# The first tile in its own arrays, the first part of x in one load from another queue, and the second tile split in halves

## The chip, the cores and the metric

The kernel runs on one core of a Trainium2 chip. The metric is the device time of one execution in microseconds (us). Before the change it is 747.11 us, the median of three runs that lie between 745.62 and 747.36.

## The reference, cut to what matters

```python
# x: (8192, 128) f32, adj: (8192, 8192) f32 (about one entry in a thousand is not zero), W: (128,)
hidden = x * W
y = adj @ hidden
x = _layernorm(x + y, axis=-1)     # (v - mean) / sqrt(var + 1e-5), over the 128 features
```

The large part is the product of an 8192 x 8192 matrix with an 8192 x 128 one. The matrix is 256 MiB in HBM and is read once.

## The kernel before

**Tiling.** The output rows are cut into 16 groups of 512 rows, and the inner dimension into 16 parts of 512. So there are 256 tiles of the matrix, each 128 partitions x 4 chunks x 512 columns (1 MiB; one chunk is 128 x 512, 2 KiB in each partition), laid out in HBM by the host so that a tile is one contiguous block (`adj_l`). The function `tile_order` says which tile comes when: the first four groups are worked through together, so that each part of x serves four tiles in a row; from tile 64 on each group is worked through alone.

**Products.** Each float32 operand is split in two: ScalarE copies it into a rounded type (`x_hi`, `a_hi`), VectorE subtracts that from the original (`x_lo`, `a_lo`). TensorE adds three products for each chunk into `sums`: `x_hi` with `a_hi`, `x_lo` with `a_hi`, `x_hi` with `a_lo`. A tile has 12 matmuls of 512 columns. In `products` (L353 to L370) the eight that read `a_hi` come first, after a wait for `hi_made` (L360), and the four that read `a_lo` last, after a wait for `lo_made` (L366). Where the tile brings a new part of x, `x_lo_made` is waited for ahead of them all (L359).

**The first tile is special.** SyncE issues its four chunks one by one, and between them the four chunks of the first part of x (L158 to L160), each with its own semaphore. ScalarE (L218 to L222), VectorE (L298 to L304) and TensorE (L381 to L388) go through it chunk by chunk, so that the first product starts before the whole tile is there. The second tile (t = 1) is already treated like all others: one load of 1 MiB (L164), one ScalarE instruction (L193), one VectorE instruction (L258).

**Order and queues.** All loads and stores are issued by SyncE (SP) on one queue, in program order: first tile, then tiles 1 to 7 without a wait, with a part of x (256 KiB, L152) after tiles 2 and 6, and so on after every fourth tile up to tile 58. From tile 8 on a load waits until VectorE has finished with the buffer (eight buffers in `raw`, L163). There are four buffers for the split tiles (L192), so ScalarE may be at most four tiles ahead of TensorE. ScalarE and VectorE work strictly in tile order. After each group there are sums to copy, turn, add to x and normalise; these lie beside the products of later tiles, and only the last group's work stands behind the last product. The order is written out by hand by offsets in tiles (`TURN_AFTER` to `STORE_AFTER`).

**Counts.** The semaphores `hi_made` and `lo_made` count instructions, four for the first tile and one for each other (`split_of`, L73), and `x_hi_made` and `x_lo_made` count four for the first part of x and one for each other (`part_of`, L76).

Of the kernel before, what the change touches and what calls it, by code (L numbers as in the profile page):

```python
# [5 lines left out]
F32 = mybir.dt.float32  # L6
F32R = mybir.dt.float32r
ALU = mybir.AluOpType
# [5 lines left out]
RAW = 8  # L14
# [19 lines left out]
def tile_order(groups, per_group):  # L34


    first = [(g, k) for k in range(per_group) for g in range(TOGETHER)]
    return first + [(g, k) for g in range(TOGETHER, groups) for k in range(per_group)]
# [9 lines left out]
    return bases  # L48


def resnorm_program(nc, x, adj, consts, out):

    PARTS, _, _, F = x.shape
    TILES = adj.shape[0]
    GROUPS = TILES // PARTS
    BLOCKS = ROWS // P
    LAST = GROUPS - 1
# [12 lines left out]
        return k if g == 0 else None  # L70


    def split_of(t):  # L73
        return t + CHUNKS

    def part_of(k):  # L76
        return k + CHUNKS

    with ExitStack() as ctx:  # L79
        def sb(name, shape, dt=F32):  # L80
# [2 lines left out]
        def sem(name):  # L83
            return ctx.enter_context(nc.semaphore(name))
# [27 lines left out]
        turned = ctx.enter_context(nc.psum_tensor("turned", [P, 2, BLOCKS, F], F32))  # L112

        consts_loaded = sem("consts_loaded")
        x_chunk_loaded = [sem(f"x_chunk_loaded{c}") for c in range(CHUNKS)]
        x_loaded = [sem(f"x_loaded{i}") for i in range(XIN)]
        chunk_loaded = [sem(f"chunk_loaded{c}") for c in range(CHUNKS)]
        tile_loaded = [sem(f"tile_loaded{s}") for s in range(RAW)]
        x_hi_made = sem("x_hi_made")
        x_lo_made = sem("x_lo_made")  # L120
# [26 lines left out]
        @block.sync  # L147
        def _(sp):
            def load_part(k):
                if k >= XIN:  # L150
                    sp.wait_ge(x_lo_made, part_of(k - XIN))
                sp.dma_start(work[:, k % XIN], x[k]).then_inc(x_loaded[k % XIN], 16)  # L152

            def store(g):
                sp.wait_ge(rows_made, (g + 1) * BLOCKS)
                sp.dma_start(out[g], o_sb).then_inc(rows_stored, 16)

            for c in range(CHUNKS):  # L158
                sp.dma_start(work[:, 0, c], x[0, :, c]).then_inc(x_chunk_loaded[c], 16)  # L159
                sp.dma_start(raw[:, 0, c], adj[0, :, c]).then_inc(chunk_loaded[c], 16)  # L160
            for t in range(1, TILES):
                if t >= RAW:
                    sp.wait_ge(lo_made, split_of(t - RAW))  # L163
                sp.dma_start(raw[:, t % RAW], adj[t]).then_inc(tile_loaded[t % RAW], 16)  # L164
                if t == RAW:
                    sp.dma_start(consts_sb[:, :], consts).then_inc(consts_loaded, 16)
                g, k = order[t]
                if g == TOGETHER // 2 and t < TOGETHER * PARTS and k + 1 < PARTS:
                    load_part(k + 1)
                done = at(t, STORE_AFTER)  # L170
                if done is not None:
                    store(done)
            for g in range(LAST):
                if bases[g] - 1 + STORE_AFTER >= TILES:
                    store(g)
            sp.wait_ge(half_made, BLOCKS // 2)
            sp.dma_start(out[LAST, :, 0:BLOCKS // 2], o_sb[:, 0:BLOCKS // 2]).then_inc(rows_stored, 16)
            sp.wait_ge(rows_made, LAST * BLOCKS + BLOCKS // 2)
            sp.dma_start(out[LAST, :, BLOCKS // 2:], o_sb[:, BLOCKS // 2:]).then_inc(rows_stored, 16)
            sp.wait_ge(rows_stored, 16 * (LAST + 2))  # L180

        @block.scalar
        def _(act):
# [5 lines left out]
            def split_tile(t):  # L189
                act.wait_ge(tile_loaded[t % RAW], raw_lap(t))  # L190
                if t >= SPLIT:
                    act.wait_ge(tile_used, t - SPLIT + 1)  # L192
                act.activation(a_hi[:, t % SPLIT], raw[:, t % RAW], ACT.Copy).then_inc(hi_made, 1)  # L193

            def copy_sums(g):
                act.wait_ge(tile_used, max(t for t, (h, _) in enumerate(order) if h == g) + 1)
# [8 lines left out]
            def norm_rows(g, b0, b1):  # L205
# [6 lines left out]
                for b in range(b0, b1):  # L212
                    act.wait_ge(rows_centred, g * BLOCKS + b - b0 + 1)
                    act.activation(o_sb[:, b], o_sb[:, b], ACT.Copy,  # L214
                                   scale=nrstd[:, b:b + 1]).then_inc(rows_made, 1)

            act.activation(root[0:1, 0:1], nc.const_aps.tensor(1.0, (1, 1), F32), ACT.Sqrt)
            for c in range(CHUNKS):  # L218
                act.wait_ge(x_chunk_loaded[c], 16)
                act.activation(x_hi[:, c], work[:, 0, c], ACT.Copy).then_inc(x_hi_made, 1)  # L220
                act.wait_ge(chunk_loaded[c], 16)
                act.activation(a_hi[:, 0, c], raw[:, 0, c], ACT.Copy).then_inc(hi_made, 1)  # L222
            for t in range(1, TILES):
                k = new_part(t)
# [24 lines left out]
        def _(vec):  # L249
# [4 lines left out]
                                  ALU.subtract).then_inc(x_lo_made, 1)  # L254

            def split_tile(t):
                vec.wait_ge(hi_made, split_of(t))
                vec.tensor_tensor(a_lo[:, t % SPLIT], raw[:, t % RAW], a_hi[:, t % SPLIT].bitcast(F32),  # L258
                                  ALU.subtract).then_inc(lo_made, 1)

            def residual(g):

# [32 lines left out]
                vec.scalar_tensor_tensor(out=nrstd[:, :], in0=newton[:, :], scalar=1.5, in1=rstd0[:, :],  # L295
                                         op0=ALU.subtract, op1=ALU.mult).then_inc(factor_made, 1)

            for c in range(CHUNKS):  # L298
                vec.wait_ge(x_hi_made, c + 1)
                vec.tensor_tensor(x_lo[:, c], work[:, 0, c], x_hi[:, c].bitcast(F32),  # L300
                                  ALU.subtract).then_inc(x_lo_made, 1)
                vec.wait_ge(hi_made, c + 1)
                vec.tensor_tensor(a_lo[:, 0, c], raw[:, 0, c], a_hi[:, 0, c].bitcast(F32),  # L303
                                  ALU.subtract).then_inc(lo_made, 1)  # L304
# [47 lines left out]
        def _(pe):  # L352
            def products(t):  # L353
                g, k = order[t]
                bank, slot = g % BANKS, t % SPLIT
                if k == 0 and g >= BANKS:
                    pe.wait_ge(sums_copied, g - BANKS + 1)
                if new_part(t) is not None:
                    pe.wait_ge(x_lo_made, part_of(k))  # L359
                pe.wait_ge(hi_made, split_of(t))  # L360
                for c in range(CHUNKS):
                    pe.matmul(sums[:, bank], x_hi[:, k * CHUNKS + c], a_hi[:, slot, c],  # L362
                              start=(k == 0 and c == 0), stop=False)
                    pe.matmul(sums[:, bank], x_lo[:, k * CHUNKS + c], a_hi[:, slot, c],  # L364
                              start=False, stop=False)
                pe.wait_ge(lo_made, split_of(t))  # L366
                for c in range(CHUNKS):
                    mm = pe.matmul(sums[:, bank], x_hi[:, k * CHUNKS + c], a_lo[:, slot, c],  # L368
                                   start=False, stop=(k == PARTS - 1 and c == CHUNKS - 1))
                mm.then_inc(tile_used, 1)  # L370

            def turn(g):
# [8 lines left out]
            for c in range(CHUNKS):  # L381
                pe.wait_ge(hi_made, c + 1)
                pe.matmul(sums[:, 0], x_hi[:, c], a_hi[:, 0, c], start=(c == 0), stop=False)  # L383
                pe.wait_ge(x_lo_made, c + 1)
                pe.matmul(sums[:, 0], x_lo[:, c], a_hi[:, 0, c], start=False, stop=False)
                pe.wait_ge(lo_made, c + 1)
                mm = pe.matmul(sums[:, 0], x_hi[:, c], a_lo[:, 0, c], start=False, stop=False)
# [37 lines left out]
```

## Time and profile before

| | us |
|---|---|
| median of the runs | 747.11 (745.62 to 747.36) |
| profiled execution | 746.18 |
| its span, first to last instruction | 744.4 |
| TensorE busy | 729.1 (98% of the span) |
| VectorE busy | 633.4 (85%) |
| ScalarE busy | 544.0 (73%) |
| mean DMA rate | 373 GB/s |

The profile is of one execution. Busy times are sums over the instructions of an engine. The chain that ended last is read back from the last instruction, at each step to what released it; 97% of it is TensorE, 1% DMA. The 40 slices are 18.6 us each, so the whole start lies within the first one, and it has to be read in narrower windows.

### The profile page before, as it was taken

The numbers are of one execution on the slowest core, as the hardware profiler recorded it, in microseconds if no ns is written. First come the engines' busy times: TensorE is split into PE (matmuls) and PEld (weight loads), VectorE is DVE, ScalarE is ACT, GpSimd is POOL, SyncE is SP. The second block draws the span as 40 slices with busy tenths as digits, with TensorE's granted clock in tenths as the row PEclk, the third lists the DMA queues.
The fourth block names the chain that finished last, engine by engine and source line by source line (L and its number), as shares of the span: only waits on it lengthen the run. The fifth ranks groups of instructions, "written<-read, shape, count | busy, mean of one in ns | idle before, by whom it ended". The sixth has DMA issues, their size and how long they took to land.

```text
span 744.4 us, 7909 instructions
## 1 busy us (share of the span) xinstructions
PE 729.1 (98%) x3136; PEld 584.4 (79%) x3136; DVE 633.4 (85%) x537; ACT 544.0 (73%) x437; POOL 0.2 (0%) x4
## 2 busy tenths in 40 slices
PE   5999999999999999999999999999999999999996
PEld 3888888888888888888888888888888888888884
DVE  4888998887998989989889798887879888798894
ACT  5777777676787777787787776877767777677772
POOL 0000000000000000000000000000000000000000
PEclk9999999999999999999999999999999999999999
DMA  8999999999999999999999999999999999999940
GB/s 300 418 420 419 419 418 420 420 417 421 422 402 420 367 367 397 363 381 389 375 372 383 356 375 392 355 390 382 391 372 361 374 385 388 388 357 370 381 166 14
DMA packets 42660, 277.40 MB, mean 373 GB/s; under 512 B 4736, under 2 KB 5632, under 8 KB 9984
## 3 DMA queue, kind: packets, MB, share of 16 engines
q1 hardware_dynamic: 42624, 276.91, 94.1%
q8 instruction: 24, 0.39, 0.2%
q14 instruction: 12, 0.10, 0.0%
HBM read 272.70 MB, written 4.19 MB: 372 GB/s over the span
## 4 chain that ended last, share of the span: by engine, by line
PE 97%; DMA 1%; ACT 0%; SPq 0%; DVE 0%; issue 0%; ACTq 0%; DVEq 0%
PE sums L364 32%; PE sums L362 32%; PE sums L368 32%; DMA raw<-adj_l 1%; PE turned L377 1%; ACT a_hi L193 0%; SPq L160 0%; SPq L159 0%; DVE stats L276 0%; DVE work L271 0%; ACT work L210 0%; ACT work L243 0%; PE turned L399 0%; ACTq L79 0%; ACT work L214 0%
## 5 line engine op out<-in xcount | busy, mean ns | idle before, releaser
L258 DVE TENSOR_TENSOR a_lo<-raw,a_hi 128x2048 fp32r<-128x2048 f32 x255 | 576.7, 2287 | 90.8 <-ACT a_hi L193 90.1
L193 ACT ACTIVATE a_hi<-raw 128x2048 fp32r<-128x2048 f32 x255 | 485.3, 1917 | 151.2 <-PE sums L368 125.7
L362 PE MATMUL sums<-a_hi,x_hi 128*128 128x512 f32 x1020 | 404.4, 396 | 2.1 <-ACT a_hi L193 2.1
L364 PE MATMUL sums<-a_hi,x_lo 128*128 128x512 f32 x1020 | 404.5, 397 | 0.0
L368 PE MATMUL sums<-a_lo,x_hi 128*128 128x512 f32 x1020 | 279.1, 395 | 0.0
L362 PEld LDWEIGHTS sums<-a_hi,x_hi 128*128 128x128 f32 x1020 | 191.7, 188 | 48.5 <-ACT a_hi L193 2.7
L364 PEld LDWEIGHTS sums<-a_hi,x_lo 128*128 128x128 f32 x1020 | 191.9, 188 | 46.6
L368 PEld LDWEIGHTS sums<-a_lo,x_hi 128*128 128x128 f32 x1020 | 191.4, 188 | 47.0
L199 ACT ACTIVATE work<-sums,consts_sb 128x512 f32<-128x512 f32 x15 | 10.2, 680 | 29.0 <-PE sums L368 29.0
L210 ACT ACTIVATE work<-work,moments 128x128 f32<-128x128 f32 x62 | 19.7, 391 | 0.8 <-DVE nrstd L295 0.8
L214 ACT ACTIVATE work<-work,nrstd 128x128 f32<-128x128 f32 x62 | 19.8, 392 | 0.0
L271 DVE TENSOR_TENSOR work<-turned,work 128x256 f32<-128x256 f32 x32 | 12.0, 417 | 7.5 <-PE turned L399 7.5
L276 DVE BATCH_NORM_STATS2 stats<-work 128x6 f32<-128x128 f32 x64 | 15.2, 281 | 0.0
L266 DVE TENSOR_TENSOR work<-x_hi,x_lo 128x512 f32<-128x512 f32 x16 | 10.9, 684 | 0.0
L253 DVE TENSOR_TENSOR x_lo<-work,x_hi 128x512 fp32r<-128x512 f32 x15 | 10.3, 684 | 0.0
L186 ACT ACTIVATE x_hi<-work 128x512 fp32r<-128x512 f32 x15 | 9.2, 614 | 0.0
L383 PE MATMUL sums<-a_hi,x_hi 128*128 128x512 f32 x4 | 3.0, 747 | 6.2 <-ACT a_hi L222 6.2
L377 PEld LDWEIGHTS turned<-consts_sb,work 128*128 128x128 f32 x60 | 7.5, 140 | 2.0
L377 PE MATMUL turned<-consts_sb,work 128*128 128x128 f32 x60 | 9.0, 272 | 0.0
L243 ACT ACTIVATE work<-sums,consts_sb 128x256 f32<-128x256 f32 x2 | 0.8, 470 | 9.2 <-PE sums L368 9.2
L383 PEld LDWEIGHTS sums<-a_hi,x_hi 128*128 128x128 f32 x4 | 1.2, 298 | 7.4 <-ACT a_hi L222 7.3
L303 DVE TENSOR_TENSOR a_lo<-raw,a_hi 128x512 fp32r<-128x512 f32 x4 | 2.8, 692 | 4.5 <-ACT a_hi L222 4.5
(24 smaller groups left out, 38.4 us busy)
## 6 DMA issues: line engine op xcount, KB each, us to landing
raw<-adj_l SPq DMA_DIRECT2D x255, 1024.0 KB, 7.7
work<-x_l SPq DMA_DIRECT2D x15, 256.0 KB, 17.2
out_l<-work SPq DMA_DIRECT2D x15, 256.0 KB, 7.9
raw<-adj_l SPq DMA_DIRECT2D x4, 256.0 KB, 4.6
work<-x_l SPq DMA_DIRECT2D x4, 64.0 KB, 3.4
out_l<-work SPq DMA_DIRECT2D x2, 128.0 KB, 1.7
consts_sb<-consts_l SPq DMA_DIRECT2D x1, 64.5 KB, 19.7
```

What stands on the lines that cost most here:

```text
L193: act.activation(a_hi[:, t % SPLIT], raw[:, t % RAW], ACT.Copy).then_inc(hi_made, 1)
L210: act.activation(o_sb[:, b], z[:, b], ACT.Identity, bias=moments[:, b, 0:1], scale=-1.0).then_inc(rows_centred, 1)
L214: act.activation(o_sb[:, b], o_sb[:, b], ACT.Copy, scale=nrstd[:, b:b + 1]).then_inc(rows_made, 1)
L253: vec.tensor_tensor(x_lo[:, cs], work[:, k % XIN], x_hi[:, cs].bitcast(F32), ALU.subtract).then_inc(x_lo_made, 1)
L258: vec.tensor_tensor(a_lo[:, t % SPLIT], raw[:, t % RAW], a_hi[:, t % SPLIT].bitcast(F32), ALU.subtract).then_inc(lo_made, 1)
L266: vec.tensor_tensor(xr, x_hi[:, cs].bitcast(F32), x_lo[:, cs].bitcast(F32), ALU.add).then_inc(residual_made, 1)
L271: vec.tensor_tensor(z[:, bs], turned[:, half, 0:BLOCKS // 2], xr[:, bs], ALU.add).then_inc(z_made, 1)
L276: vec.bn_stats(stats[:, b], z[:, b]).then_inc(stats_made, 1)
L362: pe.matmul(sums[:, bank], x_hi[:, k * CHUNKS + c], a_hi[:, slot, c], start=(k == 0 and c == 0), stop=False)
L364: pe.matmul(sums[:, bank], x_lo[:, k * CHUNKS + c], a_hi[:, slot, c], start=False, stop=False)
L368: mm = pe.matmul(sums[:, bank], x_hi[:, k * CHUNKS + c], a_lo[:, slot, c], start=False, stop=(k == PARTS - 1 and c == CHUNKS - 1))
L377: t = pe.transpose(turned[:, b // (BLOCKS // 2), b % (BLOCKS // 2)], yT[:, b * P:(b + 1) * P], ident)
```

## The change

Two new inputs hold the first tile: `adj0_l` its first chunk, `adj123_l` the other three, each contiguous in HBM. `adj_l` holds tiles 1 to 255. The first tile takes two loads instead of four. The first part of x is one load instead of four; ScalarE issues it, on its own queue, ahead of its table load. ScalarE and VectorE split this part of x in two instructions (chunk 0; chunks 1 to 3) instead of four. The second tile is still one load, but ScalarE and VectorE each make it in two instructions of two chunks, and TensorE's order in it is hi, hi, lo for chunks 0 and 1 and then for chunks 2 and 3. The counts of the semaphores move accordingly. For all tiles from 2 on, `pieces(t)` is one piece and the instructions are those of before.

```diff
+    def pieces(t):
+        n = CHUNKS if t == 0 else 2 if t == 1 else 1
+        return [(slice(i * CHUNKS // n, (i + 1) * CHUNKS // n), split_of(t) - n + i + 1) for i in range(n)]
+
     def split_of(t):
-        return t + CHUNKS
+        return CHUNKS if t == 0 else t + CHUNKS + 1
...
     def part_of(k):
-        return k + CHUNKS
+        return k + 2
...
-            for c in range(CHUNKS):
-                sp.dma_start(work[:, 0, c], x[0, :, c]).then_inc(x_chunk_loaded[c], 16)
-                sp.dma_start(raw[:, 0, c], adj[0, :, c]).then_inc(chunk_loaded[c], 16)
+            sp.dma_start(raw[:, 0, 0], adj0).then_inc(chunk_loaded, 16)
+            sp.dma_start(raw[:, 0, 1:], adj123).then_inc(chunks_loaded, 16)
...
-                act.activation(a_hi[:, t % SPLIT], raw[:, t % RAW], ACT.Copy).then_inc(hi_made, 1)
+                for cs, _ in pieces(t):
+                    act.activation(a_hi[:, t % SPLIT, cs], raw[:, t % RAW, cs], ACT.Copy).then_inc(hi_made, 1)
...
+            act.dma_start(work[:, 0], x[0]).then_inc(x_first_loaded, 16)
             act.activation(root[0:1, 0:1], nc.const_aps.tensor(1.0, (1, 1), F32), ACT.Sqrt)
-            for c in range(CHUNKS):
-                act.wait_ge(x_chunk_loaded[c], 16)
-                act.activation(x_hi[:, c], work[:, 0, c], ACT.Copy).then_inc(x_hi_made, 1)
-                act.wait_ge(chunk_loaded[c], 16)
+            act.wait_ge(x_first_loaded, 16)
+            act.activation(x_hi[:, 0:1], work[:, 0, 0:1], ACT.Copy).then_inc(x_hi_made, 1)
+            act.wait_ge(chunk_loaded, 16)
+            act.activation(a_hi[:, 0, 0], raw[:, 0, 0], ACT.Copy).then_inc(hi_made, 1)
+            act.activation(x_hi[:, 1:CHUNKS], work[:, 0, 1:CHUNKS], ACT.Copy).then_inc(x_hi_made, 1)
+            act.wait_ge(chunks_loaded, 16)
+            for c in range(1, CHUNKS):
                 act.activation(a_hi[:, 0, c], raw[:, 0, c], ACT.Copy).then_inc(hi_made, 1)
...
-                vec.wait_ge(hi_made, split_of(t))
-                vec.tensor_tensor(a_lo[:, t % SPLIT], raw[:, t % RAW], a_hi[:, t % SPLIT].bitcast(F32),
-                                  ALU.subtract).then_inc(lo_made, 1)
+                for cs, made in pieces(t):
+                    vec.wait_ge(hi_made, made)
+                    vec.tensor_tensor(a_lo[:, t % SPLIT, cs], raw[:, t % RAW, cs],
+                                      a_hi[:, t % SPLIT, cs].bitcast(F32), ALU.subtract).then_inc(lo_made, 1)
...
-                pe.wait_ge(x_lo_made, c + 1)
+                pe.wait_ge(x_lo_made, min(c, 1) + 1)
...
-        "adj_l": np.stack([tiles[g, k] for g, k in tile_order(groups, parts)]),
+        "adj0_l": np.ascontiguousarray(tiles[0, 0, :, 0]),
+        "adj123_l": np.ascontiguousarray(tiles[0, 0, :, 1:]),
+        "adj_l": np.stack([tiles[g, k] for g, k in tile_order(groups, parts)[1:]]),
```

VectorE's part for the first tile and TensorE's loop over pieces change in the same way.

## Rows read from the trace of the kernel before

**Rows 1.** The page: busy time of TensorE, and the 40 slices

```profile
PE 729.1 (98%) x3136; PEld 584.4 (79%) x3136; DVE 633.4 (85%) x537; ACT 544.0 (73%) x437; POOL 0.2 (0%) x4
...
GB/s 300 418 420 419 419 418 420 420 417 421 422 402 420 367 367 397 363 381 389 375 372 383 356 375 392 355 390 382 391 372 361 374 385 388 388 357 370 381 166 14
```

**Rows 2.** Waits, 18.7 to 738 us: engine, line, waited for, total, times, longest

```profile
ACT a_hi L193 <- PE sums L368: 125.7, 148, 1.3
...
PE turned L399 <- ACT work L243: 0.7, 1, 0.7
```

**Rows 3.** The chain that ended last, 0 to 20 us: start, duration, what

```profile
4.48 7.84 DMA raw<-adj_l
...
12.34 1.92 ACT a_hi L193
...
14.31 0.79 PE sums L362
15.10 0.43 PE sums L364
...
19.33 0.23 PE sums L364
```

**Rows 4.** Timeline of SyncE's queue from 0 us: start, duration, instruction

```profile
0.73 0.38 SPq L159 DMA_DIRECT2D work<-x_l  x1
1.17 0.42 SPq L160 DMA_DIRECT2D raw<-adj_l  x1
...
4.48 0.91 SPq L164 DMA_DIRECT2D raw<-adj_l  x2
```

**Rows 5.** DMA view, 0 to 15 us in 40 slices of 0.375 us: busy tenths, rate

```profile
DMA  0000154992999995335679999999999999999999
GB/s 0 0 0 0 38 149 157 175 126 51 288 333 320 264 234 206 117 55 102 131 173 320 378 377 437 421 393 481 415 415 437 437 415 421 415 393 415 393 481 431
```

**Rows 6.** Timeline, 0 to 30 us, the first tile: start, duration, instruction [idle before]

```profile
4.92 0.63 ACT L222 ACTIVATE a_hi<-raw 128x512 fp32r<-128x512 f32 x1 [1.91 <-DMA raw<-adj_l]
...
5.60 0.79 PE L383 MATMUL sums<-a_hi,x_hi 128*128 128x512 f32 x1 [5.60 <-ACT a_hi L222]
...
9.88 0.63 ACT L222 ACTIVATE a_hi<-raw 128x512 fp32r<-128x512 f32 x1 [0.59 <-DMA raw<-adj_l]
...
11.59 0.63 PE L387 MATMUL sums<-a_lo,x_hi 128*128 128x512 f32 x1
```

**Rows 7.** The same timeline, tiles 2 to 4 on TensorE, ScalarE and VectorE

```profile
14.83 1.91 ACT L193 ACTIVATE a_hi<-raw 128x2048 fp32r<-128x2048 f32 x1 [0.58 <-DMA raw<-adj_l]
...
17.97 1.92 ACT L193 ACTIVATE a_hi<-raw 128x2048 fp32r<-128x2048 f32 x1 [1.22 <-DMA raw<-adj_l]
18.70 0.19 PEld L362 LDWEIGHTS sums<-a_hi,x_hi 128*128 128x128 f32 x1
...
19.91 2.29 DVE L258 TENSOR_TENSOR a_lo<-raw,a_hi 128x2048 fp32r<-128x2048 f32 x1 [0.85 <-ACT a_hi L193]
...
22.73 4.49 DVE L258 TENSOR_TENSOR a_lo<-raw,a_hi 128x2048 fp32r<-128x2048 f32 x2
...
23.37 0.89 PEld L368 LDWEIGHTS sums<-a_lo,x_hi 128*128 128x128 f32 x4
...
26.17 0.89 PEld L368 LDWEIGHTS sums<-a_lo,x_hi 128*128 128x128 f32 x4
```

**Rows 8.** ScalarE alone, 20 to 50 us, tiles 7 and 11

```profile
28.59 1.92 ACT L193 ACTIVATE a_hi<-raw 128x2048 fp32r<-128x2048 f32 x1 [1.23 <-DMA raw<-adj_l]
...
40.12 1.91 ACT L193 ACTIVATE a_hi<-raw 128x2048 fp32r<-128x2048 f32 x1 [1.91 <-DMA raw<-adj_l]
```

**Rows 9.** Groups by shape, 0 to 40 us: busy, mean ns | idle before

```profile
L303 DVE TENSOR_TENSOR a_lo<-raw,a_hi 128x512 fp32r<-128x512 f32 x4 | 2.8, 692 | 4.5 <-ACT a_hi L222 4.5
L222 ACT ACTIVATE a_hi<-raw 128x512 fp32r<-128x512 f32 x4 | 2.5, 632 | 4.4 <-DMA raw<-adj_l 4.3
...
L220 ACT ACTIVATE x_hi<-work 128x128 fp32r<-128x128 f32 x4 | 1.2, 298 | 0.5 <-DMA work<-x_l 0.5
```

More of the change, by code:

```diff
@@ L48, in norm_bases, with resnorm_program @@
     return bases
-def resnorm_program(nc, x, adj, consts, out):
+def resnorm_program(nc, x, adj0, adj123, adj, consts, out):
     PARTS, _, _, F = x.shape
-    TILES = adj.shape[0]
+    TILES = adj.shape[0] + 1
     GROUPS = TILES // PARTS
@@ L114, in resnorm_program @@
         consts_loaded = sem("consts_loaded")
-        x_chunk_loaded = [sem(f"x_chunk_loaded{c}") for c in range(CHUNKS)]
+        x_first_loaded = sem("x_first_loaded")
         x_loaded = [sem(f"x_loaded{i}") for i in range(XIN)]
-        chunk_loaded = [sem(f"chunk_loaded{c}") for c in range(CHUNKS)]
+        chunk_loaded = sem("chunk_loaded")
+        chunks_loaded = sem("chunks_loaded")
         tile_loaded = [sem(f"tile_loaded{s}") for s in range(RAW)]
@@ L163, in _ @@
                     sp.wait_ge(lo_made, split_of(t - RAW))
-                sp.dma_start(raw[:, t % RAW], adj[t]).then_inc(tile_loaded[t % RAW], 16)
+                sp.dma_start(raw[:, t % RAW], adj[t - 1]).then_inc(tile_loaded[t % RAW], 16)
                 if t == RAW:
@@ L296, in factor @@
                                          op0=ALU.subtract, op1=ALU.mult).then_inc(factor_made, 1)
[L298 to L301, printed above, removed]
+            vec.wait_ge(x_hi_made, 1)
+            vec.tensor_tensor(x_lo[:, 0:1], work[:, 0, 0:1], x_hi[:, 0:1].bitcast(F32),
+                              ALU.subtract).then_inc(x_lo_made, 1)
+            vec.wait_ge(hi_made, 1)
+            vec.tensor_tensor(a_lo[:, 0, 0], raw[:, 0, 0], a_hi[:, 0, 0].bitcast(F32),
+                              ALU.subtract).then_inc(lo_made, 1)
+            vec.wait_ge(x_hi_made, 2)
+            vec.tensor_tensor(x_lo[:, 1:CHUNKS], work[:, 0, 1:CHUNKS], x_hi[:, 1:CHUNKS].bitcast(F32),
+                              ALU.subtract).then_inc(x_lo_made, 1)
+            for c in range(1, CHUNKS):
                 vec.wait_ge(hi_made, c + 1)
@@ L359, in products @@
                     pe.wait_ge(x_lo_made, part_of(k))
[L360 to L369, printed above, removed]
+                for cs, made in pieces(t):
+                    pe.wait_ge(hi_made, made)
+                    for c in range(cs.start, cs.stop):
+                        pe.matmul(sums[:, bank], x_hi[:, k * CHUNKS + c], a_hi[:, slot, c],
+                                  start=(k == 0 and c == 0), stop=False)
+                        pe.matmul(sums[:, bank], x_lo[:, k * CHUNKS + c], a_hi[:, slot, c],
+                                  start=False, stop=False)
+                    pe.wait_ge(lo_made, made)
+                    for c in range(cs.start, cs.stop):
+                        mm = pe.matmul(sums[:, bank], x_hi[:, k * CHUNKS + c], a_lo[:, slot, c],
+                                       start=False, stop=(k == PARTS - 1 and c == CHUNKS - 1))
                 mm.then_inc(tile_used, 1)
```

## The prediction

> **What bounds the kernel now.** I read the page first, then the waits after the start, the chain of the first 20 us, and last the DMA and each engine there. On the page TensorE is busy for 98% of the span [rows 1]; the busy share alone proves little, so the waits come next. From 18.7 to 738 us TensorE waits for nothing but the last group's turn (0.7 us), while ScalarE waits 125.7 us for it [rows 2]. So from tile 2 on TensorE sets the pace: it begins the `a_lo` products of tiles 3 and 4 at 23.37 and 26.17, that is 2.80 us a tile [rows 7]. Nothing of that is touched by the change: tiles 2 to 255 have the same instructions. What the change can move is the moment from which this row of products runs without a break.
>
> That moment is set by loads. The chain goes through SyncE's issues to the load of tile 1, issued at 4.48 and landed at 12.32 (4.48 + 7.84), through the whole `a_hi` copy of 1.92 us, and only from 14.31 on through TensorE [rows 3]. The first matmuls then come 0.43 us apart, from tile 2 on 0.23 us [rows 3]; at 512 columns that is the lower and the upper level of its clock, 1.2 and 2.4 GHz, though the view of the granted clock shows the upper one throughout. TensorE's first tile began at 5.60, ended at 12.22, and was broken by waits for chunks: the last chunk's copy could begin only at 9.88 [rows 6].
>
> Why are the loads late? Before 8.25 us the DMA engines are far from their rate. The slices from the fifth to the 22nd (1.5 to 8.25 us) sum to 3239 GB/s x 0.375 us = 1.21 MB, then 377 to 481 GB/s follow [rows 5]. There are two dips: 51 GB/s at 3.4 to 3.75 us and 55 to 131 at 6.0 to 7.5 us. In the second one the engines are busy only 3 to 6 tenths, though tile 1's load was issued at 4.48 [rows 4]. At 420 GB/s, the rate of most early slices of the page [rows 1], 1.21 MB take 2.9 us. With the first bytes at 1.75 they would be done by 4.65 and not 8.25: **3.6 us are lost in the start-up of the loads**. From chunk 3 (9.88) to tile 1 (12.34) to tile 2 (14.83) it is 2.5 us per MiB, the full rate [rows 6, 3, 7].
>
> **The change part by part.** I call d the time by which tile 1 lands earlier, and D the time by which tile 2's products, and with them all later ones, start earlier.
>
> *Loads.* Eight issues of 0.38 to 0.43 us on SyncE (0.73 to 4.43) become two; tile 1 is issued at about 1.7 and not 4.48 [rows 4]. That alone gives nothing: the same 2.36 MB (x 0.26, tile 0 and tile 1 1.05 each) stand ahead of tile 1's end, and the queue was not waiting for issues in the second dip. What can give something is the shape: 1024 row pieces (512 of 512 bytes, 512 of 2 KiB cut from rows 8 KiB apart) become 128 of 2 KiB for x, 128 of 2 KiB and 128 of 6 KiB, contiguous for each load. The bounds of d are 0 (both dips belong to the first microseconds, whatever is loaded) and 3.6 (both go). The nearest rows are those of the 1 MiB loads behind them, which run at 420 GB/s at once [rows 5]; but they are also later. I take two thirds, **d = 2.4**: tile 1 at 9.9, the three chunks at 9.9 - 2.5 = 7.4, chunk 0 and x (0.52 MB) near 4.5, as the slices up to there sum to 0.49 MB [rows 5].
>
> *x through ScalarE's queue.* The issue (0.4 us) stands ahead of ScalarE's table load and delays it by as much, but ScalarE has nothing to copy before 4.5, so it costs nothing. But the first product now needs all 0.26 MB of x and 0.26 of tile 0, not 0.07 and 0.26. At the 157 GB/s of those slices [rows 5] that is 1.3 us more; without the slow start 0.5. It delays chunk 0's products only, which end at about 4.5 + 0.3 + 0.63 + 1.3 = 6.7 [rows 9], still before the other chunks come.
> The Trainium skill (DMA: Bandwidth & Descriptors, section "Issuing engines are not separate DMA queues") says that loads of several issuing engines share the same 16 DMA engines and interleave, so that another issuer saves the time of the issue and nothing more. I agree, and count none for the second queue; no row here has two queues with loads. By this rule alone, with no help from the shapes, the time would be the first rival's below.
>
> *Chunks 1 to 3.* All three now wait for one landing. At 7.4, the copy takes 0.63 [rows 9], so TensorE takes up chunk 1 at 8.05. ScalarE (0.63 a chunk) and VectorE (0.69) are faster than TensorE at its lower clock (three matmuls, 1.28), so it runs on through 9 matmuls without a break.
>
> *Tile 1 in halves.* The copy of two chunks takes 1.0 us and not 1.92: from 512 columns (0.63) and 2048 (1.92) [rows 9, 7] it is 0.84 ns a column and 0.2 us fixed. The first half is there at 10.9, the undivided one would be at 11.85. TensorE is done with tile 0 at 8.05 + 9 x 0.427 = 11.9, so at this d the halving is hidden and worth 0; at d = 0 it is worth up to 0.9. Its cost, 0.2 us on ScalarE and 0.16 on VectorE, lies before tile 2's landing 2.5 us later, so it is 0 too. The changed order hi, hi, lo has the same 12 matmuls.
>
> *What sets tile 2's start then.* Two candidates, and the later one counts.
> (a) TensorE itself: from 8.05 it has 9 + 12 = 21 matmuls. In the trace the spacing of 0.43 ended some 3.8 us after products ran unbroken (14.31 to 18.1 [rows 3]). So 9 go at 0.427 until 11.85, and 12 at 0.233: tile 2 starts at 14.7.
> (b) The loads of tiles 3 and 4 and their splitting. Before, tile 3's copy began at 17.97 and its `a_lo` was ready at 19.91 + 2.29 = 22.20, while TensorE took it at 23.37: slack 1.17. Tile 4's was ready at 22.73 + 2.29 = 25.02 against 26.17: slack 1.15 [rows 7]. Tiles 7 and 11 have more: copies at 28.59 and 40.12 [rows 8] give `a_lo` at 32.8 and 44.3, needed at 23.37 + 4 x 2.80 = 34.6 and at 45.8, slack 1.75 and 1.45. After that the loads run ahead (four tiles and a part of x, 4.46 MB, take 10.6 us at 420 GB/s, TensorE 11.2). All these move earlier by d, so D can be at most d + 1.15 = 3.55, that is tile 2's start at 18.70 - 3.55 = 15.15.
> (b) is the later one: **D = 3.55 us**. Over half of the present lead of the loads is used up, so if they come later than thought, the loss shows one for one. At d = 0 D is 1.15, at d = 3.6 it is 4.75, where (a) by the same sum gives 13.5 for tile 2 and 13.95 from (b) counts.
>
> *Sum.* The tail from the last product on is unchanged. The profiled execution would take 746.18 - 3.55 = 742.6. The median of the runs is 0.93 above the profiled execution (747.11), so I put the time at 747.11 - 3.55 = **743.5**. The runs before spread over 1.7 us, and the point where the clock rises is a likely part of that: I allow 0.9 either way.
>
> **Rivals.**
> *The dips stay.* They may be a matter of the first 8 us and not of the shapes. For it: the short dip falls while everything queued is 2 KiB pieces, yet chunks of the same form move at 288 to 333 GB/s just before 5 us [rows 5]. Against it: 8 KiB rows are never seen slow. With d between 0 and 0.8, D is 1.2 to 2.0; time 747.11 - 1.6 = 745.5, within 0.3%.
> *Full rate at once.* d = 3.6, D = 4.75, time 742.4. For it: fewer pieces, 2.5 us per MiB for all later loads. Against it: even the first slices with only a few loads queued show 150 GB/s. The Trainium skill (same page, section "Anatomy of one DMA — SWDGE (gpsimd) path") fits a load by 2.0 us plus its bytes at 436 GB/s; for 2.36 MB from an issue at 0.73 that estimate lands tile 1 at 8.1 and gives about 741.8. In the trace, chunk 0's own load took 3.7 us (issued 1.17, copied from 4.92 [rows 4, 6]), and not the 2.6 of that fit.
> *Slower: the early loads fall behind.* Tiles 2 to 63 hang on a lead of 0.6 us per four tiles, and the change spends the reserve ahead of them (1.15 us). The rest of the matrix now lies in another array, elsewhere in HBM. If the rate of tiles 2 to 63 falls below 4.46 MB / 11.2 us = 398 GB/s, each four tiles cost more than TensorE's 11.2. The first four slices after the start show 418 to 420, but 356 to 397 stands in many later ones, where TensorE only asks for 374 [rows 1]. At 380 GB/s four tiles take 11.7, 15 times 0.5 is 8 us lost, less 3.5 gained: 751.5. It turns slower than before by over 0.3% from some 385 GB/s down. Nothing in the trace speaks for a change of rate, only that there is no reserve.
>
> **How the numbers follow.** What runs of this kernel can tell from no change is about 0.3%, 2.2 us: below 744.9 is faster, above 749.3 slower. Forecast (d between 0.8 and 3.2) 0.47, of which 0.04 lies above 744.9; full rate 0.19; dips stay 0.26; early loads fall behind 0.05; 0.03 for what I have not thought of, split evenly. So faster is 0.43 + 0.19 + 0.01 = 0.63, same 0.26 + 0.04 + 0.01 = 0.31, slower 0.05 + 0.01 = 0.06. The range goes from 741.8 (full rate, a little lucky clock) to 746.2 (d near 0 in a slow-clocked run); the likeliest case's own range is 742.5 to 744.8.
>
> **What would show it.** The DMA view of the first 15 us: full rate from about 5 us on, not 8; tile 1's `a_hi` halves starting near 9.9. Chunk 1's first product near 8, and one unbroken row of 0.43 us spacings from there that turns to 0.23 around 12. Tile 2's products at about 15.1, and up to tile 4 small waits of TensorE for `a_lo` or `a_hi`. After that tile spacing 2.80. It is wrong if tile 1 lands after 11.5, if TensorE waits for loads between tiles 5 and 63, or if the last product does not end some 3.5 us earlier.

## The result, and the profile after

The changed kernel takes **741.83 us**, the median of five runs (741.49 to 742.72); before, five runs give 747.11 (745.62 to 747.77). The ratio is 0.9934, with a 95% interval of 0.9919 to 0.9948: 5 us, faster by twice the 0.3% that the prediction took as the least that tells. The profiled execution took 742.03 us with a span of 740.2; before it was 746.18 and 744.4. So the median fell by 5.3 us and the profiled execution by 4.15. The difference between the two is a lesson of its own, below.

The page of the changed kernel (busy time of TensorE, and the rate in the 40 slices), to be set beside [rows 1]:

```profile
PE 727.7 (98%) x3136; PEld 583.5 (79%) x3136; DVE 633.0 (86%) x536; ACT 543.5 (73%) x436; POOL 0.2 (0%) x4
...
GB/s 369 417 420 419 418 418 419 420 418 422 420 421 418 368 373 402 370 360 402 367 367 400 352 374 397 346 382 389 381 392 376 363 368 392 375 363 386 386 147 14
```

The page hardly shows what happened: the busy shares are those of before, and only the first slice has gone up, from 300 to 369 GB/s. From the second slice on the rates are as before, so the loads of tiles 2 to 63 are as fast as they were from their new place in HBM.

The DMA view of the changed kernel, 0 to 15 us in slices of 0.375 us, answers [rows 5]:

```profile
DMA  0000459699999989998998889998999989989899
GB/s 0 0 0 0 44 169 273 257 355 459 464 393 410 393 322 568 393 415 350 481 502 372 371 371 568 415 393 355 350 574 426 393 371 481 502 371 393 350 502 481
```

Both dips are gone. The rate climbs over five slices and is full from 3.4 us on (but for one slice at 322); before it was full from 8.25 on.

The timeline of the changed kernel, 0 to 27 us (start, duration, instruction, idle time before it), answers [rows 4, 6, 7]:

```profile
0.73 0.40 ACTq L223 DMA_DIRECT2D work<-x_l  x1
0.73 0.38 SPq L164 DMA_DIRECT2D raw<-adj_l  x1
...
1.64 0.90 SPq L169 DMA_DIRECT2D raw<-adj_l  x2
...
4.61 0.61 ACT L228 ACTIVATE a_hi<-raw 128x512 fp32r<-128x512 f32 x1
...
5.28 0.79 PE L401 MATMUL sums<-a_hi,x_hi 128*128 128x512 f32 x1 [5.28 <-ACT a_hi L228]
...
6.14 1.67 ACT L232 ACTIVATE a_hi<-raw 128x512 fp32r<-128x512 f32 x3 [0.50 <-DMA raw<-adj_l]
...
6.82 0.79 PE L401 MATMUL sums<-a_hi,x_hi 128*128 128x512 f32 x1
...
8.66 2.00 ACT L199 ACTIVATE a_hi<-raw 128x1024 fp32r<-128x1024 f32 x2 [0.85 <-DMA raw<-adj_l]
...
10.83 0.63 PE L380 MATMUL sums<-a_hi,x_hi 128*128 128x512 f32 x1
...
13.90 0.39 PE L380 MATMUL sums<-a_hi,x_hi 128*128 128x512 f32 x1
...
18.57 0.76 PEld L386 LDWEIGHTS sums<-a_lo,x_hi 128*128 128x128 f32 x4 [0.28 <-DVE a_lo L269]
```

Chunks 1 to 3 are copied from 6.14, tile 1 from 8.66 (before: 12.34 [rows 3]). From 6.82 on TensorE has no wait until tile 3's `a_lo` at 18.57. Tile 1 begins at 10.83 and tile 2 at 13.90. Before, tile 2's first product was this one:

```profile
18.93 0.40 PE L362 MATMUL sums<-a_hi,x_hi 128*128 128x512 f32 x1
```

So tile 2 is 5.03 us earlier. Not all of that arrives. I followed the start of each matmul through both traces: the lead is 5.03 us at tile 2, 4.92 from tile 4 on, 4.38 from tile 12 on, and then shrinks evenly by 0.19 to 4.19 at the last product. The even part is not explained, and it is not a property of the kernel: in a second profile of the same kernel (experiment 5) the lead is 4.26 at tile 12 and still 4.25 at the last product. The two steps are waits.

Waits of the changed kernel, 17 to 735 us (engine, line, waited for, total, times, longest), to be set beside [rows 2], where TensorE had none of them:

```profile
PEld sums L386 <- DVE a_lo L269: 1.3, 4, 0.6
...
PEld sums L380 <- ACT a_hi L199: 0.2, 1, 0.2
```

The larger step is at tile 11. Timelines of ScalarE, VectorE and TensorE there, one after the other:

```profile
32.61 1.92 ACT L199 ACTIVATE a_hi<-raw 128x2048 fp32r<-128x2048 f32 x1 [0.57 <-DMA raw<-adj_l]
37.21 1.92 ACT L199 ACTIVATE a_hi<-raw 128x2048 fp32r<-128x2048 f32 x1 [2.68 <-DMA raw<-adj_l]
...
39.16 2.29 DVE L269 TENSOR_TENSOR a_lo<-raw,a_hi 128x2048 fp32r<-128x2048 f32 x1 [2.31 <-ACT a_hi L199]
...
41.51 1.20 PE L386 MATMUL sums<-a_lo,x_hi 128*128 128x512 f32 x4 [0.21 <-DVE a_lo L269]
```

Tile 11's load kept ScalarE waiting for 2.68 us (1.91 before [rows 8]), though the other loads with a part of x ahead of them make it wait only 1.24. The DMA view of 32.5 to 35 us shows one transfer more than the kernel's own:

```profile
q8 instruction: 1, 0.02, 2.7%
```

By the packet records it is 16 KiB and takes 1.07 us, from 33.0 on, on one of the 16 engines, and the packet of a tile that starts as it ends takes 0.81 instead of 0.31. A load is done when its slowest engine is done: until then the first and the last engine of a load landed 0.3 us apart, from tile 11 on 1.8. Before, the same fetch came at 36.8, the engines were 1.6 us apart already, and TensorE had the slack to bear it. In the profiles of experiments 5 and 9 the fetch comes at 33.1 and tile 11 is late as well (copies at 37.34 and 37.27); in that of experiment 12 it comes at 27.5, and the late tile is tile 9. No run moves the fetch alone, so the tie rests on these four traces.

### The profile page after: what moved, and what is told of

Its sections match the earlier page's. It is cut to its first block, busy times and chain, and to the rows that moved or that the text cites. A ratio compares the mean times of both kernels' runs of the same rounds, so it can differ in the third digit from the quotient of the medians.

```text
span 740.2 us, 7902 instructions
## 1 busy us (share of the span) xinstructions
PE 727.7 (98%) x3136; PEld 583.5 (79%) x3136; DVE 633.0 (86%) x536; ACT 543.5 (73%) x436; POOL 0.2 (0%) x4
## 3 DMA queue, kind: packets, MB, share of 16 engines
HBM read 272.70 MB, written 4.19 MB: 374 GB/s over the span
## 4 chain that ended last, share of the span: by engine, by line
PE 93%; DMA 4%; DVE 1%; ACT 1%; SPq 0%; issue 0%; ACTq 0%; DVEq 0%
PE sums L386 31%; PE sums L382 31%; PE sums L380 31%; DMA raw<-adj_l 4%; PE turned L395 1%; DVE a_lo L269 1%; ACT a_hi L199 1%; SPq L169 0%; DVE stats L287 0%; DVE work L282 0%; ACT work L216 0%; ACT work L253 0%; SPq L158 0%; PE turned L417 0%; SPq L165 0%
## 5 line engine op out<-in xcount | busy, mean ns | idle before, releaser
L269 DVE TENSOR_TENSOR a_lo<-raw,a_hi 128x2048 fp32r<-128x2048 f32 (+1 forms) x256 | 576.6, 2278 | 89.3 <-ACT a_hi L199 88.2
L199 ACT ACTIVATE a_hi<-raw 128x2048 fp32r<-128x2048 f32 (+1 forms) x256 | 485.4, 1910 | 149.7 <-PE sums L386 118.6
L292 DVE BATCH_NORM_AGGREGATE moments<-stats 128x2 f32<-128x6 f32 x64 | 6.0, 156 | 0.0
```

The source lines that it names most:

```text
L199: act.activation(a_hi[:, t % SPLIT, cs], raw[:, t % RAW, cs], ACT.Copy).then_inc(hi_made, 1)
L269: vec.tensor_tensor(a_lo[:, t % SPLIT, cs], raw[:, t % RAW, cs], a_hi[:, t % SPLIT, cs].bitcast(F32), ALU.subtract).then_inc(lo_made, 1)
```

## The experiments

Unless said otherwise each time is the median of five runs, against 747.0 to 747.3 us for the kernel before in the same sessions. "Tile 1's copy" is the start of the first `a_hi` copy of tile 1 in the profiled execution, which follows the landing by 0.02 to 0.04 where ScalarE waits for it. Each landing is read from one profile. How well it repeats is seen where first loads are the same: 12.34 before and 13.12 in experiment 4; 8.66 in the changed kernel, 8.66, 8.70 and 8.66 in experiments 5, 9 and 12, and 9.09 in experiment 8.

**1. Laid out apart, still eight loads.** `x0c` (4 x 128 x 128) and `adj0c` (4 x 128 x 512) hold each chunk as one contiguous block.

```diff
-                sp.dma_start(work[:, 0, c], x[0, :, c]).then_inc(x_chunk_loaded[c], 16)
-                sp.dma_start(raw[:, 0, c], adj[0, :, c]).then_inc(chunk_loaded[c], 16)
+                sp.dma_start(work[:, 0, c], x0c[c]).then_inc(x_chunk_loaded[c], 16)
+                sp.dma_start(raw[:, 0, c], adj0c[c]).then_inc(chunk_loaded[c], 16)
```

> The kernel before, with its first-tile chunks and its four pieces of x each contiguous in HBM, but still eight loads in the same order from SyncE. Theory A (the slow start comes from the strides: rows of 2 KiB cut 8 KiB apart and rows of 512 bytes cut 2 KiB apart): the dips go, tile 1's copy starts near 8.7 instead of 12.34, time about 743. Theory B (it comes from the number of loads and of small row pieces, 1024 here as before): tile 1's copy stays near 12.3, time about 747.1. Theory C (the first microseconds are slow whatever is loaded) is already against the changed kernel's trace, which shows no dip; it would give 12.3 too.

Measured: 746.04 (eight runs), ratio 0.9982 (0.9970 to 0.9995), tile 1's copy at 11.66. The DMA view, 0 to 15 us:

```profile
GB/s 0 0 0 0 33 138 97 224 378 213 201 149 216 197 251 365 260 262 306 229 268 289 410 475 284 284 371 393 437 371 415 437 415 355 437 453 377 448 421 481
```

The deep dips are milder, but full rate still comes only near 8 us. In landing the strides alone explain 0.7 of 3.7 us, which is no more than two profiles with the same loads can differ by (12.34 and 13.12); in time they are worth 1.3 us.

**2. Two loads for the first tile, still cut out of 8 KiB rows; x as before.**

```diff
-            for c in range(CHUNKS):
+            sp.dma_start(work[:, 0, 0], x[0, :, 0]).then_inc(x_chunk_loaded[0], 16)
+            sp.dma_start(raw[:, 0, 0], adj[0, :, 0]).then_inc(chunk_loaded[0], 16)
+            for c in range(1, CHUNKS):
                 sp.dma_start(work[:, 0, c], x[0, :, c]).then_inc(x_chunk_loaded[c], 16)
-                sp.dma_start(raw[:, 0, c], adj[0, :, c]).then_inc(chunk_loaded[c], 16)
+            sp.dma_start(raw[:, 0, 1:], adj[0, :, 1:]).then_inc(chunk_loaded[1], 16)
```

> The kernel before, with chunks 1 to 3 of the first tile as one load of 6 KiB rows, still cut out of the 8 KiB rows of the tile; x still four loads. Six issues, 768 row pieces instead of 1024. Theory A (strides): most of the dips stay, tile 1's copy at 11 to 12.3. Theory B (number of pieces and loads): about 40% of the 3.7 us comes back, tile 1's copy near 10.8, time about 745.5.

Measured: 744.00, ratio 0.9960 (0.9946 to 0.9973), tile 1's copy at 11.39. Fewer pieces bring a quarter of it. The time fell by more (3.3 by the medians, 2.2 between the two profiled executions) than the copy did (0.95): chunks 1 to 3 arrive together, so TensorE's products ran unbroken from 9.41 on, and the clock rose at 14.0, early in tile 1, not after it.

**3. x as one load by ScalarE; the four chunks as before.**

```diff
-                sp.dma_start(work[:, 0, c], x[0, :, c]).then_inc(x_chunk_loaded[c], 16)
+            act.dma_start(work[:, 0], x[0]).then_inc(x_chunk_loaded[0], 16)
```

> The kernel before, with the first part of x as one load issued by ScalarE and the chunks as before (four loads of 2 KiB rows 8 KiB apart): 640 row pieces instead of 1024, five loads. Theory A (strides of the matrix chunks): dips stay, tile 1's copy at 11.5 to 12.3. Theory B (count, and the 512-byte pieces most of all): tile 1's copy at 10 or earlier, time 745 or less.

Measured: 742.92, ratio 0.9944 (0.9931 to 0.9956), tile 1's copy at 10.24. This part alone brings 4.4 of the 5.2 us. It changes two things, the number of loads and the queue; experiment 11 takes them apart.

**4. The halves alone.** The edit is the change's `pieces` with `n = 2 if t == 1 else 1`, nothing else.

> The kernel before, with tile 1 made in two halves and nothing else. My sum of before: the first half is ready 0.92 us earlier (13.4 instead of 14.31), and since the loads leave a slack of 1.15 us, all of it arrives at the end: time about 746.2, 0.9 less. The rival (the rise of TensorE's clock stays where it is in time, and the products before it run at the lower level): the earlier matmuls give only part of it, 0.5 or less.

Measured: 746.84 (eleven runs), ratio 0.9991 (0.9982 to 1.0000): 0.5 us by the medians, less than the 0.92 of my sum, and not clear of nothing, as the interval reaches 1. Its profiled execution can't settle the size, since its start was worse (tile 1's copy at 13.12), but it shows how much the clock can take. Windows of that kernel (busy time of each engine, then granted clock, DMA share, GB/s):

```profile
9.00:12.80 3.80, 2.00 (x6) 0.72 (x4) 0.69 (x1) 0.63 (x1) 0.00 (x0) 1.00 1.02 410
12.90:19.60 6.70, 5.37 (x13) 4.26 (x14) 4.39 (x3) 4.74 (x4) 0.00 (x0) 0.50 1.02 427
19.70:24.00 4.30, 4.30 (x20) 3.46 (x19) 3.44 (x4) 3.67 (x4) 0.00 (x0) 1.00 1.01 418
```

The clock was up until 12.8 us. TensorE had waited 1.5 us for chunk 3 before that and was idle again from 12.5 to 14.2, and all of tile 1 and a little of tile 2 ran at the lower level (0.50: 1.2 GHz), whatever the halves had won. (The view counts a stretch before the trace's first clock record as the upper level, here until 9.4 us; there the spacing of the products tells the level.)

**5. The changed kernel once more**, as the base for the next three.

> The changed kernel once more, as the base for the three below on the same chip. Tile 1's copy near 8.7, tile 2's first product near 13.7, time 5.2 less than before.

Measured: 741.85, ratio 0.9933 (0.9920 to 0.9947), tile 1's copy at 8.66, tile 2 at 13.87: the start repeats to a few hundredths.

**6. All loads from SyncE.**

```diff
+            sp.dma_start(work[:, 0], x[0]).then_inc(x_first_loaded, 16)
             sp.dma_start(raw[:, 0, 0], adj0).then_inc(chunk_loaded, 16)
...
-            act.dma_start(work[:, 0], x[0]).then_inc(x_first_loaded, 16)
```

> The changed kernel with the load of x issued by SyncE ahead of the first chunk, not by ScalarE. Theory B (number of pieces and loads; the queue is no matter): tile 1's copy within 0.3 of 8.7, the time within 0.5 of the changed kernel's. Rival (the second queue itself is what helps, since SyncE's one queue is served by one generator of pieces): the dips come back in part, tile 1's copy at 10 or later, tile 2 a microsecond or more later.

Measured: 744.09, ratio 0.9962 (0.9949 to 0.9974), tile 1's copy at 11.15. "The queue is no matter" falls: with the same three loads and the same bytes the second queue is worth 2.2 us, and the two intervals are apart. With x ahead on SyncE the other loads are issued 0.46 us later (chunks 1 to 3 at 1.63, not 1.17), which is a small part of the 2.5 us by which tile 1 is late. Timeline and DMA view of this kernel:

```profile
4.14 0.63 ACT L228 ACTIVATE a_hi<-raw 128x512 fp32r<-128x512 f32 x1 [0.54 <-DMA raw<-adj_l]
...
8.66 1.67 ACT L232 ACTIVATE a_hi<-raw 128x512 fp32r<-128x512 f32 x3 [3.48 <-DMA raw<-adj_l]
...
11.15 2.00 ACT L200 ACTIVATE a_hi<-raw 128x1024 fp32r<-128x1024 f32 x2 [0.81 <-DMA raw<-adj_l]
```

```profile
GB/s 0 0 0 0 93 218 306 273 360 295 164 344 279 246 399 279 306 218 355 295 377 371 415 328 393 437 459 415 415 393 382 448 437 431 388 415 492 437 393 393
```

Chunk 0 is there even earlier than in the changed kernel (4.14 against 4.61), and x too. It is the load of chunks 1 to 3 that is late, 8.66 against 6.14. Its landings by engine say how: half the engines have it by 6.07 (changed kernel 6.04), but the last at 8.64 (6.12). Four packets of 6 KiB at 5.6 us take 0.8 to 1.1 us, where 0.23 is usual. The records don't name a packet's engine, so it is likely, not shown, that such packets are what made the last engines late. In the kernel before the same shows in 2 KiB packets: mostly 84 ns, but 0.65 to 1.0 us for ten of them at 2.9 to 3.3 us, and 1.2 to 1.9 us for six at 4.9 to 5.4.

**7. The changed kernel with the first tile cut out of 8 KiB rows.**

```diff
-            sp.dma_start(raw[:, 0, 0], adj0).then_inc(chunk_loaded, 16)
-            sp.dma_start(raw[:, 0, 1:], adj123).then_inc(chunks_loaded, 16)
+            sp.dma_start(raw[:, 0, 0], adj0[:, 0]).then_inc(chunk_loaded, 16)
+            sp.dma_start(raw[:, 0, 1:], adj0[:, 1:]).then_inc(chunks_loaded, 16)
```

`adj0` is the whole first tile here.

> The changed kernel, but chunk 0 and chunks 1 to 3 are cut out of one array with 8 KiB rows, so the first tile isn't laid out apart. Same number of loads and of row pieces. Theory B (count): tile 1's copy stays near 8.7, same time. Theory A (strides): tile 1's copy at 10 or later, 1 to 2 us longer. The run with contiguous chunks but eight loads gained only 0.7, so I expect a loss of 0.5 to 1.

Measured: 743.19, ratio 0.9951 (0.9938 to 0.9963), tile 1's copy at 9.90.

```profile
GB/s 0 0 0 0 66 22 55 344 120 158 218 328 421 421 393 492 448 432 410 393 415 524 415 371 371 546 393 415 393 366 382 486 459 404 459 481 393 393 371 546
```

The layout is worth 1.3 us, and the rate is short only in the first 4 us; the second dip is absent, as in all kernels of this study that start with two queues. Tile 4 starts at 20.87, 1.25 later than in the changed kernel, just as tile 1's copy is 1.24 later, though the clock is up at 10.6 already: the loads set tile 4's start.

**8. Later parts of x one tile later.**

```diff
-                if g == TOGETHER // 2 and t < TOGETHER * PARTS and k + 1 < PARTS:
+                if g == TOGETHER - 1 and t < TOGETHER * PARTS and k + 1 < PARTS:
```

> The changed kernel, with each later part of x (k = 1 to 15) loaded one tile later: behind tiles 3, 7, 11 ..., not ahead of them. In the changed kernel's trace TensorE waits 0.11 us for tile 3's a_lo and 0.54 for tile 11's; both have a part of x (0.6 us of the queue) ahead of them. If the lead of the loads is what ends these waits, tile 11's copy starts at 36.6 and not 37.2, both waits go, and the last product comes 0.5 to 0.65 us earlier. Rival: tiles 4, 8, 12 take over the wait, since their part of x now lands right before them: nothing gained, or up to 0.3 lost.

Measured: 741.40, ratio 0.9929 (0.9917 to 0.9942). In its profile TensorE waits for nothing from tile 1 on, as expected, with the lead of 4.21 us kept from tile 2 to the end (4.19). But that execution began slower (chunks 1 to 3 at 6.60, tile 1 at 9.09, clock up later), so its last product is where the changed kernel's is, 733.59. 0.45 us by the medians is what remains, and the two intervals overlap: it is the fastest kernel here, but not told apart from the change.

**9. Without the halves.** The edit is `n = CHUNKS if t == 0 else 1` in the changed kernel, and the counts that go with it.

> The changed kernel with tile 1 made in one piece again. In the changed kernel's trace the whole a_hi would be ready at 8.66 + 1.92 = 10.6 and TensorE is free for tile 1 at 10.83; the whole a_lo at 12.9, when the undivided order needs it after eight matmuls, at about 12.9. So the halving should be hidden: time within 0.3 of 741.85, tile 2's start within 0.2 of 13.7. Rival: it is worth the 0.92 us by which the first half is earlier, time 742.8.

Measured: 741.76, ratio 0.9932 (0.9919 to 0.9946), tile 2's start at 14.03 (changed kernel 13.90), tile 4's at 19.66 (19.62). The halves are worth nothing.

**10. The queues exchanged.**

```diff
-            sp.dma_start(raw[:, 0, 0], adj0).then_inc(chunk_loaded, 16)
-            sp.dma_start(raw[:, 0, 1:], adj123).then_inc(chunks_loaded, 16)
+            sp.dma_start(work[:, 0], x[0]).then_inc(x_first_loaded, 16)
...
-            act.dma_start(work[:, 0], x[0]).then_inc(x_first_loaded, 16)
+            act.dma_start(raw[:, 0, 0], adj0).then_inc(chunk_loaded, 16)
+            act.dma_start(raw[:, 0, 1:], adj123).then_inc(chunks_loaded, 16)
```

> The changed kernel with the queues exchanged: x issued by SyncE, both loads of the first tile by ScalarE, all later ones by SyncE. Theory Q (the start is good when the first loads come through two queues, so that neither has to feed all of it): tile 1's copy near 8.7, time near 741.9, unlike the run with all on SyncE (11.15, 744.1). Rival S (the run with all on SyncE was slow because x stood ahead of the matrix in SyncE's order and moved everything behind it): the second queue is of no help, or hurts, since tile 1 now runs beside chunks 1 to 3 and not behind them: chunks 1 to 3 at 8 or later.

Measured: 744.57 (seven runs), ratio 0.9968 (0.9958 to 0.9979). Both theories are half right. The rate has no dip:

```profile
GB/s 0 0 0 0 55 147 175 360 366 525 426 366 333 431 371 426 410 328 437 492 393 464 366 410 519 437 371 371 355 508 486 377 371 437 546 371 393 415 502 437
```

But tile 1 and chunks 1 to 3 now run beside each other. The timeline:

```profile
10.16 1.67 ACT L232 ACTIVATE a_hi<-raw 128x512 fp32r<-128x512 f32 x3 [4.85 <-DMA raw<-adj_l]
...
10.85 0.79 PE L401 MATMUL sums<-a_hi,x_hi 128*128 128x512 f32 x1 [4.24 <-ACT a_hi L232]
```

Tile 1 had landed at 8.72, chunks 1 to 3 at 10.14: what is needed first came last. All engines work in tile order, so the good rate was of no use.

**11. x as one load, but by SyncE; the four chunks as before.** The edit of experiment 3 with the load issued by SyncE ahead of the chunks.

> The kernel before with the first part of x as one load, issued by SyncE ahead of the four chunks of the first tile. Against the same with ScalarE as the issuer (tile 1's copy at 10.24, time 742.9, 4.4 less than before). Theory Q (the second queue matters): tile 1's copy at 11.2 or later, time 744.5 or more. Theory B (the count matters, 640 pieces instead of 1024): as with ScalarE, 10.2 and 743.

Measured: 743.63, ratio 0.9963 (0.9950 to 0.9975), tile 1's copy at 11.13, against 742.92 and 10.24 with ScalarE as the issuer. By these numbers the second queue is worth 0.9 us of landing here, 0.7 of time. Experiment 6 is the stronger witness: it has its comparison, experiment 5, in its own session, while 3 and 11 come from two sessions and their intervals overlap a little.

**12. Experiment 8 with TensorE's clock raised ahead.**

```diff
...
+            vec.memset(warm[:, :].bitcast(F32), 1.0).then_inc(warm_made, 1)
...
+            pe.wait_ge(warm_made, 1)
+            for _ in range(8):
+                pe.matmul(turned[:, 1].rearrange("p b f -> p (b f)"), warm[:, 0:P], warm[:, :], start=True, stop=True)
```

> The changed kernel with later parts of x loaded one tile later (741.4) and, ahead of the first product, eight matmuls of 512 columns on a constant tile, into a bank that is only written over later, so that TensorE's clock has risen before the real products. If the clock is what sets tile 2's start (14.7 in the profile of that run, of which 0.8 above what loads and splitting allow), the real products are 0.23 apart from the start and tile 2 starts at 13.9: 0.2 to 0.8 us less, 740.6 to 741.2. Rival: tile 1 lands at 9.1 whatever TensorE does and TensorE just waits, with a fall of the clock in the waits: no gain, or up to 1 us lost.

Measured: 741.63, ratio 0.9932 (0.9920 to 0.9945). The clock did rise: the eight matmuls take 1.45 to 4.97, and from the first real product on the timeline shows the short spacing. Tile 2 starts at 13.11, 0.79 earlier than in the changed kernel and 1.61 earlier than in experiment 8. Then the loads take most of it back: against the kernel before, the lead falls from 5.82 at tile 2 to 5.27 at tile 3 and to 4.62 at tile 10. ScalarE's timeline of this kernel, tiles 9 and 10:

```profile
31.38 1.92 ACT L201 ACTIVATE a_hi<-raw 128x2048 fp32r<-128x2048 f32 x1 [2.00 <-DMA raw<-adj_l]
33.85 1.92 ACT L201 ACTIVATE a_hi<-raw 128x2048 fp32r<-128x2048 f32 x1 [0.56 <-DMA raw<-adj_l]
```

The late tile here is tile 9. Tile 20 starts at 64.71, against 64.95 in the changed kernel and 65.12 in experiment 8. A faster TensorE mostly waits more. Of the 1.61 us over experiment 8, 0.41 are left at tile 20 and 0.52 at the last product, and the medians of the two (741.63 and 741.40) don't show even that.

**Together**, by tile 1's copy and time:

| kernel | queues at the start | loads, row pieces | contiguous | tile 1's copy | time |
|---|---|---|---|---|---|
| before | 1 | 8, 1024 | no | 12.34 | 747.1 |
| 1 | 1 | 8, 1024 | yes | 11.66 | 746.04 |
| 2 | 1 | 6, 768 | no | 11.39 | 744.00 |
| 11 | 1 | 5, 640 | x only | 11.13 | 743.63 |
| 6 | 1 | 3, 384 | yes | 11.15 | 744.09 |
| 3 | 2 | 5, 640 | x only | 10.24 | 742.92 |
| 7 | 2 | 3, 384 | x only | 9.90 | 743.19 |
| changed | 2 | 3, 384 | yes | 8.66 | 741.8 |

Experiment 4 has the first loads of before, experiments 5, 8, 9 and 12 those of the changed kernel, and in experiment 10 tile 1 didn't come last. No kernel with one queue has tile 1 before 11.1, however few its loads and however they lie. With two queues the layout is worth another 1.2.

## Why the prediction was right in its direction and short in its size

The forecast was 743.5, faster; measured 741.83, inside the range of 741.8 to 746.2 by a hair, and below the likeliest case's own range (742.5 to 744.8). What came is the rival "full rate at once", to which I gave 0.19 and 742.4. The fit of the Trainium skill that I set beside it (DMA: Bandwidth & Descriptors, section "Anatomy of one DMA — SWDGE (gpsimd) path") had tile 1 landing at 8.1; it landed at 8.64. That fit is stated for loads that GpSimd issues, and here SyncE and ScalarE issue them, so its closeness is a single case. That the time lies in the range at all is in part luck: two terms that the sum lacks work against each other, 1.1 us of the medians and 0.54 for a wait at tile 11. Experiment 8, which lacks that wait, took 741.40 and would lie outside.

- *What bounds the kernel, and that all gain must come from the moment tile 2 starts*: right. Tiles from 2 on are 2.80 apart in both traces, but for the two waits of the changed kernel, and the lead is made before 14 us.
- *d, the earlier landing of tile 1, 2.4*: **mis-sized**; measured 3.68 (12.34 to 8.66; each from one profile, and the kernel before may land 0.8 later, as experiment 4 does). My upper bound of 3.6, the time lost in the two dips, was the value itself. The mix "two thirds" rested on nothing but caution.
- *"So it costs nothing" and "count none for the second queue"*: **wrong**, and this is why d came out too small. I followed the Trainium skill (DMA: Bandwidth & Descriptors, section "Issuing engines are not separate DMA queues"), by which the issuer saves its issue time and nothing else. Experiment 6 moves only the issuer of one load and loses 2.2 us of time and 2.5 of landing, where the issue itself is 0.46; experiment 11 loses 0.7 of time beside experiment 3. The measurement decides: at this start, two queues are more than one. That the loads run on shared engines holds, and experiment 10 shows it: tile 1, on one queue, takes its share from chunks 1 to 3 on the other.
- *The shape of the loads*: right as a cause, but too large a term. The sum gave all of its 2.4 to the shape and nothing to the queue. With the same shapes on one queue tile 1's copy stays at 11.15 (experiment 6), so the shape brings 1.2 and the second queue the other 2.5; the two errors hide one another in part. Alone, contiguity brings 0.7 of landing, fewer pieces 0.95 to 1.2; they don't add up.
- *x as one load delays the first product by 0.5 to 1.3 us*: it did not. Chunk 0's first product came at 5.28 and not after 5.60 [rows 6]. It needs both loads: x was complete at 4.37, where its first quarter had come at 2.67, but chunk 0 came at 4.17 and not at 4.89.
- *Chunk 1 near 8.05, a run from there*: 6.82, unbroken as said.
- *The halving is hidden*: right. Experiment 9, 741.76 against 741.85.
- *(b) bounds the lead by d + 1.15*: right in kind. With the measured d it gives 4.83; the lead was 5.03 at tile 2 and then 4.92, 0.09 more, once TensorE had waited for the `a_lo` of tile 3, one of the two tiles that the sum named as the tightest. Tile 11, for which I had counted a slack of 1.45, became the second stop, as a fetch of instructions that I had not looked for made one engine late: 0.54 us.
- *The sum.* For the profiled execution: 746.18 less the lead at the last product, 4.19, is 741.99; it took 742.03. So the mechanism accounts for all of it. For the median I carried over the 0.93 us by which the runs lay above the profile, and that was the **second mis-sized term**. What puts an execution there is argued, not shown. The moment when the clock comes up is a part of it: of the 38 runs of the kernel before in the experiments' sessions, the eight with a mean granted clock of 0.998 took 746.6 on average and the eleven with 0.992 took 747.5. But the three slowest (748.3 to 748.8) had 0.997, so there is another part, perhaps the landing of the loads. In the changed kernel the clock counts for little: the clock rose at 11.4, 11.3 and 9.9 us in the two profiles of it and that of experiment 9, and tile 4 starts at 19.62 to 19.66 in all. The loads are what TensorE waits for, and a late clock hides behind them. The runs agree in part: the five of experiment 5 lie within 0.3 us, the five of the first session within 1.2, where those before spread over 2. So 1.7 us were missing from the forecast: 1.3 from d and 1.1 from the medians (0.93 before, and the 0.20 by which the changed kernel's runs lie below its profile), less the 0.64 between 4.83 and 4.19, most of it tile 11.
- *Slower, since the early loads fall behind*: did not happen; the first slices show 417 to 420 GB/s. But that the reserve would be used up was right, and little is left to win beside it: experiments 8 and 12 win in the waits or at tile 2 and end within 0.5 us of the change.

**What stays open.** Why the second queue helps. Packets of 2 or 6 KiB that take over 0.6 us and start later than 2.8 us are seen in all six profiles of kernels that start on one queue (before, 1, 2, 4, 6, 11; 4 to 19 packets in each). Of the eight profiles with two queues only that of experiment 3 has one (0.62 us); four of them have two to eight such packets (0.6 to 0.8 us), but at 1.7 to 2.5 us. No run shows what the held packets wait for.

## What to carry to other kernels

Where one engine is busy to the end, the start is a place to look: read the first 15 us in slices of a third of a microsecond, and compare the rate there with the steady one; the difference in bytes tells about how much can be won (3.6 us by that count here, and 3.7 came). Few, large, contiguous first loads, given to two queues with the order of need kept on each, won 3.7 us of landing here; what is needed next must not be put beside what is needed now. And a time that depends on luck (here when the clock rises) is not a constant to add to a sum: ask whether the change makes something else come last, which hides it.

## What the runs showed of the hardware that I had not expected

- A second issuing queue for a single 256 KiB load was worth 2.5 us of landing of what comes behind it on the first queue (experiment 6 against the changed kernel), with the same bytes and pieces.
- A load is as late as its slowest engine, and the lag stayed: in experiment 6 half the engines had chunks 1 to 3 at 6.07, the last at 8.64, and ten microseconds later the engines were still 2.0 us apart.
- A fetch of 16 KiB of instructions takes 1.07 us on one engine and comes about every 29 us. In the changed kernel a tile right behind it was late by 1.5 us, which cost 0.54 us, as the loads had no reserve; three more profiles show the same order of events.
- In experiment 4 TensorE's clock fell again within the second of two waits of 1.5 and 1.7 us with 1.2 us of products between them: the granted clock is 1.00 until 12.8 us and 0.50 from 12.9 to 19.6.
